# Alignment's forward wave: differences on GpSimd for eight rows at once instead of for each row

## The diff under test

The rings R and M hold 32 rows. GpSimd waits for the last row of a span (eight rows; 4, 3 and 2 at the end) and then takes both differences of the whole span with one instruction each, of 64 partitions by 512 elements instead of 64. The second difference is taken from the row itself and filed one step later, where before it was taken from the row before. ND becomes a pair of buffers that hold one span each, ScalarE takes the signs of each difference with its own instruction, and VectorE waits for GpSimd only from row 32 on, for the span that held the ring's slot. What each engine subtracts, and from what, is otherwise the same.

```diff
@@ -2194,7 +2194,7 @@
             cost_by_step = a["dtw_cost"][:, 0:NC * NF * W].rearrange("b (k s w) -> b k s w", k=NC, w=W)
             signs_of_row = a["dtw_signs"].rearrange("b (k r w) -> b r k w", k=NC, w=2 * W)
             signs_of_step = a["dtw_signs"][:, 0:NC * NF * 2 * W].rearrange("b (k s w) -> b k s w", k=NC, w=2 * W)
-            sections = [(0, 32), (32, 64), (64, 96), (96, P), (P, 160), (160, NSTEP - 1)]
+            spans = [(l, l + 8) for l in range(0, 160, 8)] + [(160, 164), (164, 167), (167, NSTEP)]
             sign_steps = [(0, 48), (48, 80), (80, 112), (112, 144), (144, 160), (160, NSTEP)]
             sign_rows = [(0, 32), (32, 64), (64, 96), (96, P), (P, 144), (144, L)]
             with ExitStack() as own:
@@ -2203,11 +2203,11 @@
 
                 flat_cost = tmp("CD", [P, NF * W])
                 CD = flat_cost[0:LN, :].rearrange("p (s w) -> p s w", w=W)
-                ND = tmp("ND", [LN, 32, 2, W])
+                ND = tmp("ND", [LN, 2, 2, 8, W])
                 SG = tmp("SG", [LN, NF, 2, W], BF16)
                 flat = tmp("CC", [P, 6144])
-                R = tmp("R", [LN, 4, W + 1])
-                M = tmp("M", [LN, 4, W])
+                R = tmp("R", [LN, 32, W + 1])
+                M = tmp("M", [LN, 32, W])
                 aa = tmp("aa", [P, 2 * B])
                 CRP = tmp("CRP", [P, 3, B, D], BF16)
                 normalise(X, XN, True, 1e-5)
@@ -2280,15 +2280,12 @@
                             fetch(g)
                         nc.scalar.copy(by_row[0:32, 4 * S:6 * S].rearrange("p (i n) -> p i n", n=512),
                                        ones[0:32, :].unsqueeze(1).broadcast_to([32, 4, 512])).then_inc(tail_cleared, 1)
-                        for s0, s1 in sections:
-                            for l in range(s0, s1, 8):
-                                act.wait_ge(row_free, at(row_free, 3 + l + 8))
-                                nc.scalar.activation(SG[:, l:l + 8, :, :].rearrange("p s i w -> p (s i w)"),
-                                                     ND[:, l % 32:l % 32 + 8, :, :].rearrange("p s i w -> p (s i w)"),
-                                                     ACT.Sign).then_inc(sign_made, 1)
-                        act.wait_ge(row_free, at(row_free, 3 + NSTEP))
-                        nc.scalar.activation(SG[:, NSTEP - 1, :, :].rearrange("p i w -> p (i w)"),
-                                             ND[:, 8, :, :].rearrange("p i w -> p (i w)"), ACT.Sign).then_inc(sign_made, 1)
+                        nc.scalar.copy(SG[:, 0, 1, :], ones[0:LN, 0:W])
+                        for i, (s0, s1) in enumerate(spans):
+                            n = s1 - s0
+                            act.wait_ge(row_free, at(row_free, i + 1))
+                            nc.scalar.activation(SG[:, s0:s1, 0, :], ND[:, i % 2, 0, 0:n, :], ACT.Sign)
+                            nc.scalar.activation(SG[:, s0 + 1:s1 + 1, 1, :], ND[:, i % 2, 1, 0:n, :], ACT.Sign).then_inc(sign_made, 1)
                         chase(act, nc.scalar.copy, 0)
 
                     @block.tensor
@@ -2316,7 +2313,7 @@
 
                     @block.sync
                     def _(sp):
-                        sp.dma_start(R[:, 3, :], a["dtw_start"]).then_inc(loaded, 16)
+                        sp.dma_start(R[:, 31, :], a["dtw_start"]).then_inc(loaded, 16)
                         sp.wait_ge(cost_cleared, 16)
                         for g, (lo, hi) in enumerate(rows_of):
                             for m in range(4 * (g // 4), 4 * (g // 4) + 4):
@@ -2332,7 +2329,7 @@
                         sp.dma_start(column, a["dtw_column"]).then_inc(column_in, 16)
                         sp.wait_ge(tail_cleared, at(tail_cleared, 1))
                         for g, ((s0, s1), (lo, hi)) in enumerate(zip(sign_steps, sign_rows)):
-                            sp.wait_ge(sign_made, at(sign_made, -(-s1 // 8)))
+                            sp.wait_ge(sign_made, at(sign_made, [x for _, x in spans].index(s1) + 1))
                             for b in range(B):
                                 sp.dma_start(signs_of_step[b, :, s0:s1, :], SG[32 * b + 1:32 * b + 1 + NC, s0:s1, :, :].rearrange("p s i w -> p s (i w)")).then_inc(signs_stored[g], 16)
                             sp.wait_ge(signs_stored[g], at(signs_stored[g], 32))
@@ -2353,11 +2350,11 @@
                             dve.wait_ge(pe_out, at(pe_out, m + 1))
                             nc.vector.tensor_scalar(DD[:, m, :], ps[:, m, :], aa[:, b:b + 1], 0.0, ALU.add, ALU.max).then_inc(dist2, 1)
                         dve.wait_ge(loaded, at(loaded, 16))
-                        dve.sem_inc(row_free, 3)
                         step = Steps()
                         def row(s, q, prev):
 
-                            dve.wait_ge(row_free, at(row_free, s + 1))
+                            if s >= 32:
+                                dve.wait_ge(row_free, at(row_free, [x > s - 32 for _, x in spans].index(True) + 1))
                             nc.vector.tensor_tensor(M[:, q, :], R[:, prev, 0:W], R[:, prev, 1:W + 1], ALU.min)
                             nc.vector.stream_shuffle(R[:, q, 0:1], R[:, prev, W:W + 1], down).then_inc(dve_step, 1)
                             dve.wait_ge(dve_step, at(dve_step, step.next()))
@@ -2366,12 +2363,10 @@
                                                          R[:, q, 0:1], ALU.min, ALU.add).then_inc(row_made, 1)
                             dve.wait_ge(row_made, at(row_made, s + 1))
 
-                        for g, (s0, s1) in enumerate(sections):
-                            if g < 5:
-                                dve.wait_ge(skewed[g], at(skewed[g], 32))
-                            for l in range(s0, s1):
-                                row(l, l % 4, (l + 3) % 4)
-                        row(NSTEP - 1, 0, 3)
+                        for l in range(NSTEP):
+                            if l % 32 == 0 and l <= P:
+                                dve.wait_ge(skewed[l // 32], at(skewed[l // 32], 32))
+                            row(l, l % 32, (l + 31) % 32)
 
                         def tables(i):
 
@@ -2437,25 +2432,18 @@
                             pool.wait_ge(context_split, at(context_split, 4 * j + 3))
                             nc.gpsimd.tensor_tensor(part[:, 2], left, part[:, 1], ALU.subtract).then_inc(context_split, 1)
                             pool.wait_ge(context_split, at(context_split, 4 * j + 4))
-                        def differences(s, slot, q, prev):
-
-                            pool.wait_ge(row_made, at(row_made, s + 1))
-                            nc.gpsimd.tensor_tensor(ND[:, slot, 0, :].rearrange("p s w -> p (s w)"), R[:, q, 0:W], M[:, q, :], ALU.subtract)
-                            nc.gpsimd.tensor_tensor(ND[:, slot, 1, :].rearrange("p s w -> p (s w)"), R[:, prev, 0:W], R[:, prev, 1:W + 1],
-                                                    ALU.subtract).then_inc(row_free, 1)
-
-                        for g, (s0, s1) in enumerate(sections):
-                            for l in range(s0, s1):
-                                if g and l % 8 == 0:
-                                    pool.wait_ge(sign_made, at(sign_made, l // 8 - 3))
-                                differences(l, slice(l % 32, l % 32 + 1), l % 4, (l + 3) % 4)
-                        pool.wait_ge(sign_made, at(sign_made, 18))
-                        differences(NSTEP - 1, slice(8, 9), 0, 3)
+                        for i, (s0, s1) in enumerate(spans):
+                            n, q = s1 - s0, s0 % 32
+                            pool.wait_ge(row_made, at(row_made, s1))
+                            if i >= 2:
+                                pool.wait_ge(sign_made, at(sign_made, i - 1))
+                            nc.gpsimd.tensor_tensor(ND[:, i % 2, 0, 0:n, :], R[:, q:q + n, 0:W], M[:, q:q + n, :], ALU.subtract)
+                            nc.gpsimd.tensor_tensor(ND[:, i % 2, 1, 0:n, :], R[:, q:q + n, 0:W], R[:, q:q + n, 1:W + 1], ALU.subtract).then_inc(row_free, 1)
                         chase(pool, nc.gpsimd.tensor_copy, 1)
                 advance((squares, 1), (norms, 1), (dist2, 8), (dist, 8), (pe_out, 8 + NT), (cst, 1), (cleared, 5), (loaded, 16), (context_split, 8),
                         *((x, 16 * 4) for x in dist_stored), *((x, 32) for x in skewed), *((x, 32) for x in signs_stored), (path_in, 16 * (3 + 6)),
-                        (signs_by_row[0], 16 * 8), (signs_by_row[1], 16 * 4), (sign_made, NSTEP // 8 + 1), (table_made, 3), (tail_chased, 2), (chased, 2), (member_made, 3),
-                        (column_in, 16), (tail_cleared, 1), (row_free, 3 + NSTEP), (row_made, NSTEP), (x_used, NT))
+                        (signs_by_row[0], 16 * 8), (signs_by_row[1], 16 * 4), (sign_made, len(spans)), (table_made, 3), (tail_chased, 2), (chased, 2), (member_made, 3),
+                        (column_in, 16), (tail_cleared, 1), (row_free, len(spans)), (row_made, NSTEP), (x_used, NT))
 
         def store():
```

## The program it belongs to

```python
x = x + jnp.tanh(g_xattn[2]) * _L2_xattn_ref(ctx_1024, _layernorm(x, axis=-1))

def _L2_xattn_ref(teacher_features, student_features):   # [2, 154, 256], [2, 1024, 256]
    ...
    def _dtw_cost(D):                                    # D: distances, 154 x 1024
        row0 = jnp.cumsum(D[0])
        def row_step(prev_row, d_row):
            first = d_row[0] + prev_row[0]
            def col_step(left, inp):
                d_ij, up, diag = inp
                r = d_ij + jnp.minimum(jnp.minimum(up, left), diag)
                return (r, r)
            _, rest = lax.scan(col_step, first, (d_row[1:], prev_row[1:], prev_row[:-1]))
            row = jnp.concatenate([first[None], rest])
            return (row, row)
        _, rows = lax.scan(row_step, row0, D[1:])
        return jnp.concatenate([row0[None], rows], axis=0)
    def _backtrack(R, T1, T2):
        ...
            cd = jnp.where((i > 0) & (j > 0), R[i - 1, j - 1], BIG)
            cu = jnp.where(i > 0, R[i - 1, j], BIG)
            cl = jnp.where(j > 0, R[i, j - 1], BIG)
            choice = jnp.argmin(jnp.stack([cd, cu, cl]))
        ...
    def _align_one(small, large):
        D = _pairwise_euclidean(small, large)
        R = _dtw_cost(D)
        i_idx, j_idx, valid = _backtrack(R, T_small, T_large)
        contrib = small[i_idx] * valid[:, None].astype(small.dtype)
        return jnp.zeros((T_large, d), dtype=small.dtype).at[j_idx].add(contrib)
    return jax.vmap(_align_one)(teacher_features, student_features)
```

## The kernel as it stood

| what | value |
| --- | --- |
| time, median of 3 runs | 2771.23 us (2770.02 to 2774.86) |
| time of the profiled execution | 2768.5 us |
| its span | 2766.7 us |
| first to last VectorE minimum of the forward wave | 1651.8 to 1786.4 us of the span |
| VectorE busy, 1651.8 to 1787.3 us | 123.66 us of 135.50 |
| GpSimd (POOL) busy, same stretch | 99.61 us |
| ScalarE busy, same stretch | 26.76 us |
| TensorE busy, same stretch | 6.60 us |

### One profiled run, no edit

How to read it: one execution, slowest core, us unless ns; L and a number is a source line. 1 busy time by engine, 2 the same in 40 slices (tenths; PEclk the granted TensorE clock), 3 DMA queues, 4 the chain that set the end, 5 groups by cost and what they waited for, 6 DMA issues and landing times. The chain is left out here.

```text
span 2766.7 us, 40380 instructions
## 1 busy us (share of the span) xinstructions
PE 1959.1 (71%) x12717; PEld 1407.8 (51%) x12717; DVE 1172.8 (42%) x3387; ACT 845.8 (31%) x2452; POOL 709.2 (26%) x1241
## 2 busy tenths in 40 slices
PE   4975899939994978888636750001499994997796
PEld 3324899934453534444526720000499992454696
DVE  3565111144664766666352259821411114465111
ACT  2531111111772346666300121121111111675131
POOL 0120222211550012222102337631022221453121
PEclk8986899977996989999858975555599996898698
DMA  4112999930001222121016622100399972000595
GB/s 145 27 35 77 348 325 326 325 104 0 13 14 39 74 72 48 43 44 29 21 59 228 228 83 44 22 6 1 129 362 323 329 261 87 7 14 20 208 347 201
DMA packets 245908, 350.48 MB, mean 127 GB/s; under 512 B 34199, under 2 KB 197432, under 8 KB 244949
## 3 DMA queue, kind: packets, MB, share of 16 engines
q1 hardware_dynamic: 226645, 311.05, 34.7%
q0 software_dynamic: 18784, 36.08, 3.8%
q10 hardware_dynamic: 320, 1.44, 0.3%
HBM read 290.25 MB, written 47.22 MB: 122 GB/s over the span
## 5 line engine op out<-in xcount | busy, mean ns | idle before, releaser
L1069 PEld LDWEIGHTS banks<-e_xt,w 128*128 128x128 f32 x3488 | 415.3, 195 | 7.2 <-issue 1.4
L1069 PE MATMUL banks<-e_xt,w 128*128 128x128 f32 x3488 | 416.0, 278 | 1.1 <-DMA w<-in_L_ffn_w_dram 1.1
L1082 PE MATMUL banks<-w,XN 128*128 128x256 f32 x1744 | 396.1, 379 | 0.0
L1082 PEld LDWEIGHTS banks<-w,XN 128*128 128x128 f32 x1744 | 322.2, 190 | 39.0
L1121 ACT ACTIVATE XN<-banks 128x512 f32<-128x512 f32 x180 | 107.5, 597 | 654.4 <-PE banks L1069 654.4
L1042 POOL DMA_INDIRECT expert_results<-XN,dest x121 | 119.1, 984 | 588.0 <-DVE XN L1160 480.8
L1902 DVE TENSOR_REDUCE s_part_max<-banks 128x1 f32<-128x512 f32 (+1 forms) x320 | 190.8, 634 | 103.3 <-PE banks L1838 58.0
L1038 POOL DMA_INDIRECT XN<-expert_rows,source x121 | 117.6, 972 | 388.1 <-POOLq L765 218.6
L1943 ACT ACTIVATE s_PT<-banks 128x512 f32<-128x512 f32 (+3 forms) x384 | 173.9, 491 | 122.6 <-PE banks L1861 103.6
L2314 PE MATMUL banks<-t_CRP,XT 128*128 128x256 bf16 x48 | 9.1, 316 | 270.2 <-DVE XT L2399 270.2
L1147 DVE COPY e_xt<-banks 128x128 f32<-128x128 f32 x194 | 47.4, 286 | 351.0 <-PE banks L1060 351.0
(11 more groups left out here) (426 smaller groups left out, 3590.8 us busy)
## 6 DMA issues: line engine op xcount, KB each, us to landing
w<-in_L_ffn_w_dram SPq DMA_DIRECT2D x156, 1024.0 KB, 7.7
w<-in_L_ffn_W_dram SPq DMA_DIRECT2D x38, 1024.0 KB, 9.1
w<-in_L_ffn_w_dram SPq DMA_DIRECT2D x48, 512.0 KB, 4.9
expert_rows<-XN SPq DMA_DIRECT2D x5, 2048.0 KB, 8.3
XN<-expert_results SPq DMA_DIRECT2D x16, 512.0 KB, 6.5
XT<-expert_results SPq DMA_DIRECT2D x12, 512.0 KB, 8.1
s_QS<-q_parts SPq DMA_DIRECT2D x96, 64.0 KB, 2.9
s_KS<-k_parts SPq DMA_DIRECT2D x96, 64.0 KB, 3.0
```

The costliest lines, as they stand in the source:

```text
L1069: ins = nc.tensor.matmul(ps[:, H_OUT + par * 2 + f // 4, f % 4 * P:(f % 4 + 1) * P], w1[:, u, k, f * P:(f + 1) * P], xt[:, par, k, :], sta ...
L1082: ins = nc.tensor.matmul(ps[:, Y_OUT[par], 0:D], hT[:, par, f, :], w2[:, u, f, :], start=(f == 0), stop=(f == fc - 1))
```

## Expected

VectorE's chain of 169 rows was taken to bound the kernel where the change acts. +0.75 us for each of 21 spans gave +15.5 us, later signs under 1 us, new waits nothing: 2786 us expected, between 2756 and 2797.

## Measured

The kernel now needs 0.51% more time.

The changed kernel takes 2787.61 us (2781.62 to 2791.13, 4 runs) against 2773.0 (2770.02 to 2774.86, 4 runs): ratio 1.0051, 95% interval 1.0029 to 1.0074, slower by 14 us. The profiled execution took 2781.62 us, with a span of 2779.9 against 2766.7.

The account below looks back on a forecast made before the run.

Parts of the forecast that it names:

- VectorE sets the wave, and GpSimd is in its way: In the wave, VectorE's minimum, shuffle and scan set the 0.801 us row pitch; GpSimd costs the scan 0.101 us, 0.81 per eight rows.
- only one of a row's two small subtractions meets VectorE: Before the change, one of GpSimd's two 64-element subtractions per row meets the scan; the other falls into VectorE's shuffle.
- Both exclude each other while reading, the first one in holds on: Scan and GpSimd subtraction can't read together: scan first, 0.34 us and subtraction 0.37; nearly together, 0.46 and 0.28.
- The held time grows with the instruction, less some 0.2 us: Each large subtraction stops a minimum or scan for 0.99 us less some 0.2: 1.55 us per eight rows, +0.75 net.
- Later signs at the end, under 1 us: At the end of the wave, signs that come later add under 1 us.
- VectorE's new waits cost nothing: VectorE's waits in the wave, for a span over 20 rows old, cost nothing.
- The rival, that a long instruction lets VectorE in between its elements: The scan's 0.101 us mostly goes, 169 times: -17 us, 2754 us; chance of faster by over 0.2% was 0.21.

## Review

### Why the prediction was right, and which term was too large

The main cause: a scan or minimum of VectorE with two inputs can't read while a GpSimd subtraction reads, and the one that is in first holds on. With a span of eight rows in one instruction, GpSimd's two subtractions take 1.20 and 1.03 us, of which only 0.47 and 0.36 are hidden from VectorE. So in the changed kernel two instructions of VectorE behind each span are stretched by 0.73 and 0.68 us. With GpSimd's subtractions replaced by fills of the same size, which read nothing, both stretches were gone in every row, the wave from first to last minimum took 118.7 us instead of 147.4, and the kernel 2758.11 us instead of 2787.61.

**VectorE sets the wave, and GpSimd is in its way: right.** Before the change every row started 0.801 us after the last, 0.1 us of which the scan lost to GpSimd. The kernel whose GpSimd only wrote ran the same rows at 118.7 / 168 = 0.706 us, so the kernel before lost 15.9 us to the conflict over the wave, 0.76 us for eight rows (forecast: 0.81). That only one of a row's two small subtractions meets VectorE was right too: the minimum, in which the first one begins, took 216 to 219 ns in all 169 rows.

**Both exclude each other while reading, the first one in holds on: right.** That it isn't the writing or the waits was shown by the fills. That it is the reading and not the arithmetic is seen in a later stage of the kernel before: a GpSimd copy of one column, which subtracts nothing and takes 0.18 us alone (median of 153), took 0.64 us when it began inside a two-input instruction of VectorE, and ended 0.04 us after it. It can't be the copy's writing that was held, for the fills, which write, took their 0.52 us beside scans and minimums alike. That it isn't the memory of the rings was shown by letting GpSimd subtract an unrelated tensor from itself: the scan behind it still took 0.93 us and the minimum 0.90, and the kernel 2784.35 us. The Trainium skill, SBUF — State Buffer, "Who interferes with whom", says that a VectorE instruction with two SBUF inputs contends with a GpSimd instruction that reads SBUF and not with one that only writes it; the runs agree on both halves, 0.34 us for the scan over a fill and 1.07 over a subtraction.

**The held time grows with the instruction, less some 0.2 us: right in kind, too large in size.** The forecast took 1.93 ns an element, its large end from a subtraction of other tensors, so 0.99 us of reading in each of the two, less some 0.2 us hidden in each, and put this at 1.55 us for a span of eight rows (these terms give 1.58). Measured were 0.73 + 0.68 = 1.41 us. The traces make the sum in another way. The scan ends 0.15 us after the first subtraction, so of its usual 0.34 us the first 0.19 ran while GpSimd held it; the minimum ends 0.08 us after the second, so of its 0.22 us the first 0.14 did. GpSimd is also ahead, by 0.28 us of the scan and by 0.22 of the minimum. Hidden are 0.28 + 0.19 = 0.47 and 0.22 + 0.14 = 0.36 us, held are the recorded durations less these: 1.20 - 0.47 = 0.73 and 1.03 - 0.36 = 0.67 us. The forecast left out part of GpSimd's instruction as not reading, and hid too little of the rest. (These rows can't tell a hold to the end of the subtraction from one that ends a constant time sooner.) The same sum gives 0.01 and 0.03 us at 128 elements.

So a full span of eight costs 1.41 - 0.76 = 0.65 us more than before, not 0.75. The other small excess was to take the last rows as a full span, 21 in all: up to the last minimum's start the spans of four and three rows cost 0.49 and 0.12 us, 0.61 together, where eight rows of before had cost 0.76. So there are 20 times 0.65 = 13.0 us less 0.15, where 15.5 were forecast; the trace has 12.8 us more wave.

**Later signs at the end, under 1 us: right.** From the last minimum to VectorE's first work on the signs it takes 7.4 us (1799.23 to 1806.64), before 6.9 (1786.39 to 1793.28). Of this 0.5 us, 0.14 is the last minimum's own stretch. With the 12.8 us of the wave that is the span's 13.2 us, to 0.1.

**VectorE's new waits cost nothing: right.** With the rings of 32 rows and their later waits alone, and GpSimd still going row by row, the kernel took 2772.5 us, ratio to before 0.9987 (0.9974 to 0.9999), and the wave 134.3 us instead of 134.6.

**The rival, that a long instruction lets VectorE in between its elements, fell.** It would have given 2754 us. The scan behind a long subtraction took 1.07 us and ended only after it.

The changed kernel came out at 2787.61 us where 2786 was forecast. Part of this nearness is luck: the forecast added its 15.5 us to 2771.23 us, and the kernel before came out at 2773.0 with a fourth run, so a sum that was too large met a start that was too low. The profiled executions differ by 13.1 us and the ratio gives 14 with an interval from 8 to 21, so the nearness of the medians isn't proof of the terms; the traces are.

### What to carry to other kernels

Where GpSimd works beside a chain of short two-input instructions on VectorE, count not its busy time but how long each of its reading instructions lasts, and what VectorE does meanwhile: busy GpSimd fell from 709 to 657 us over the span while the wave grew by 12.8 us. Batching saves GpSimd's fixed cost, which was free here, and gives up the gaps between VectorE's own reads, in which short instructions hide. Of the three sizes measured the best is the one that just fits such a gap: two rows (121.6 us for the wave), not one (134.6) and not eight (147.4). No other size was run.

### What the hardware showed that was not expected

The cost isn't monotonic in the size of GpSimd's instruction, for a few hundredths of a microsecond decide who is in first. At 64 elements, in 150 of 169 rows the second subtraction began 0.00 to 0.04 us after the scan, which then took 0.44 to 0.47 us; in 18 rows it began 0.05 to 0.06 us after it, and there the scan took its 0.34 us and the subtraction waited, 0.37 to 0.38 us instead of 0.28. At 128 elements, in 72 of the 84 full spans it began 0.12 to 0.17 us into the scan, which was undisturbed in each.

The conflict isn't one of subtractions alone, and the number of inputs isn't the whole condition. Two places behind the wave, in the trace of the kernel before:

```profile
1800.74 1.23 DVE L2386 SCALAR_TENSOR_TENSOR t_CD<-XN,t_CD 128x1024 f32<-128x1024 bf16 x1
1801.37 0.64 POOL L2240 COPY t_CD<-XT 128x1 f32 x1 [0.51 <-issue]
...
1823.48 0.74 DVE L2397 TENSOR_SCALAR t_CD<-XT,t_CD 26x1024 f32<-26x1024 f32 x1
1823.84 0.43 POOL L2240 COPY t_CD<-XT 128x1 f32 x1 [0.54 <-issue]
```

A copy of one column has a median of 0.18 us over its 153 times. Here it took 0.64 us beside a VectorE instruction with two tensors, and 0.43 beside one that reads one tensor and a single column; both times it ended 0.04 to 0.05 us after VectorE's instruction. The shuffle's unchanged 0.14 us over a subtraction is thus not proof for all instructions with one input; it also reads only one element a partition.

Equal sizes don't take equal time on GpSimd. Of 64x512 elements the first subtraction of a span, R - M, took 1204 ns (median); an unrelated tensor less itself, X - X, took 1068 in the same place; the second subtraction, R less R shifted by one, took 1032, and a fill 517. Both first ones begin while VectorE's minimum is at work, so a short wait may be in them. The difference between R - M and X - X grows with the size, from 0.07 us at 256 elements to 0.13 at 512, so a fixed wait isn't all of it; what it is stays open.
